# Overlapping 128-column slices for the transposes of x and attention, and an order of its own for the first batch's preparation

**Profiler page.** The page is one execution under the profiler, slowest core; times in us unless marked ns, Lnnn a source line. Parts: engine busy times, 40 slices in busy tenths (PEclk is TensorE's granted clock), DMA queues, the critical chain, the costliest instruction groups (busy, mean ns, idle before and its releaser), DMA issues.

```text
span 2957.2 us, 83101 instructions
## 1 busy us (share of the span) xinstructions
PE 2814.1 (95%) x35288; PEld 2339.8 (79%) x35288; DVE 1922.5 (65%) x4320; ACT 1426.5 (48%) x3570; POOL 226.6 (8%) x173
## 2 busy tenths in 40 slices
PE   5999999999999999999999999999999999999997
PEld 5777888887788877888787788887778888788885
DVE  2366666666766666767666666666666666676664
ACT  2355455445455445454545455544545544545543
POOL 0200000000000000000000000000000000000000
PEclk8999999999999999999999999999999999999997
DMA  6300000000000000000000000000000000000000
GB/s 195 96 8 18 20 20 20 17 7 20 19 20 20 20 6 18 18 20 21 20 7 17 18 20 20 20 12 12 18 20 20 20 18 6 20 18 20 21 8 3
DMA packets 68455, 68.16 MB, mean 23 GB/s; under 512 B 31932, under 2 KB 51100, under 8 KB 68092
## 3 DMA queue, kind: packets, MB, share of 16 engines
q1 hardware_dynamic: 68092, 62.86, 7.2%
HBM read 51.86 MB, written 10.98 MB: 21 GB/s over the span
## 4 chain that ended last, share of the span: by engine, by line
PE 87%; DVE 6%; ACT 3%; DMA 2%; issue 1%; SPq 0%; DVEq 0%; ACTq 0%
PE work L558 50%; PE work L572 9%; PE scores L730 9%; DVE qB L1089 4%; PE heads_out L767 4%; PE scores L717 4%; PE heads_out L749 4%; PE heads_out L755 3%; PE heads_out L771 2%; PE work L781 2%; DMA ip_nat<-in_ctx 2%; ACT V L812 1%; DVE kB L1083 1%; ACT attT L812 1%; DVE part L1140 1%
## 5 line engine op out<-in xcount | busy, mean ns | idle before, releaser
L1089 DVE TENSOR_REDUCE qB<-scores 112x4 fp32r<-112x16 f32 (+3 forms) x800 | 576.7, 771 | 88.8 <-PE scores L717 88.8
L912 ACT ACTIVATE prob<-scores 125x448 f32<-125x448 f32 (+1 forms) x960 | 496.9, 554 | 36.0 <-PE scores L730 34.3
L1106 DVE TENSOR_TENSOR quad<-work,quad 125x448 f32<-125x448 f32 (+1 forms) x480 | 299.8, 625 | 191.0 <-PE work L558 163.8
L558 PE MATMUL work<-prob_hi,Gh 125*125 125x448 f32 (+1 forms) x960 | 373.4, 389 | 0.0
L558 PE MATMUL work<-prob_hi,Gl 125*125 125x448 f32 (+1 forms) x960 | 350.8, 365 | 0.0
L1101 DVE SCALAR_TENSOR_TENSOR quad<-prob,prob_hi 125x448 f32<-125x448 f32 (+1 forms) x480 | 295.8, 616 | 29.1 <-ACT prob L912 27.9
L910 ACT ACTIVATE prob_hi<-scores 125x448 fp32r<-125x448 f32 (+1 forms) x480 | 267.9, 558 | 94.0 <-PE scores L730 94.0
L513 POOL TENSOR_TENSOR t_f<-t_sq,minus_half 112x16 f32<-112x16 f32 x64 | 125.3, 1959 | 2328.2 <-DVE t_sq L1114 2328.2
L812 ACT ACTIVATE khl<-work 125x320 fp32r<-125x320 f32 (+1 forms) x192 | 83.9, 437 | 338.0 <-PE work L558 338.0
L730 PE MATMUL scores<-qTA,kA 32*125 32x112 f32 (+1 forms) x3840 | 244.9, 284 | 1.6 <-ACT prob L912 1.6
L730 PEld LDWEIGHTS scores<-qTA,kA 32*125 32x125 f32 (+1 forms) x3840 | 185.8, 184 | 60.6 <-issue 44.5
(11 more groups left out here) (213 smaller groups left out, 6356.1 us busy)
## 6 DMA issues: line engine op xcount, KB each, us to landing
ctx_nat<-in_ctx SPq DMA_DIRECT2D x32, 750.0 KB
x_nat<-in_x SPq DMA_DIRECT2D x32, 140.0 KB, 8.5
out<-y_out SPq DMA_DIRECT2D x32, 140.0 KB, 2.0
v_bd<-sp_v_dram SPq DMA_DIRECT2D x32, 100.0 KB
khl<-ip_k_dram SPq DMA_DIRECT2D x32, 100.0 KB
ip_k_dram<-ip_k SPq DMA_DIRECT2D x10, 300.0 KB, 10.4
ip_nat<-in_ctx SPq DMA_DIRECT2D x10, 240.0 KB
V<-ip_v_dram SPq DMA_DIRECT2D x32, 50.0 KB
```

The lines of the kernel that those rows point to most:

```text
L558: mm = nc.tensor.matmul(dst, lhsT, rhs, start=(n == 0), stop=(n == len(pairs) - 1))
L912: nc.scalar.activation(prob[0:rows, buf, c, :].rearrange("p (h s) -> p h s", h=HG), src, ACT.Exp)\
L1089: last = v.tensor_reduce(qB[:, n * HG:(n + 1) * HG, 1, s:s + 1], scores[0:S, 0:HG, t0:t1], AX_X, ALU.max, negate=True)
L1106: v.tensor_tensor(quad[0:rows, n % 2, part, :], w[0:rows, 0:GW], quad[0:rows, n % 2, part, :], ALU.mult).then_inc(freed_dve, 1)
```

**Old kernel.**

- time, median of 3 (us): 2959.18 (2958.69 to 2962.15)
- profiled execution: its own time / its span (us): 2958.94 / 2957.2
- TensorE matmul busy (PE): 2814.1 us, 95%
- VectorE busy (DVE): 1922.5 us, 65%
- ScalarE busy (ACT): 1426.5 us, 48%
- chain that ended last, by engine: PE 87%, DVE 6%, ACT 3%, DMA 2%
- preparation of batch 0: from about 102 us of the span on

**Task.**

```python
# layer 0: text = context rows 0..370, ip = the last 4 rows
q = heads(x @ W_q);  k_t, v_t = heads(text @ W_k), heads(text @ W_v)
probs = softmax(q k_t^T * scale);  text_out = probs @ v_t
sem   = l2norm(probs @ text) @ l2norm(ip)^T
p_ip  = softmax(q k_ip^T * scale + 0.5 * sem) * spatial_mask
x1    = (text_out + p_ip @ v_ip) @ W_out + b_out + x
# layer 1: four softmaxes over rows 0..76, 77..80, 81..84, 85..374, each with its own k and v weights
y     = (sum of the four attentions of x1 @ to_q_w) @ to_out_w + to_out_b + x1
```

**Modification.** The third slice of x and of attention now covers columns 192 to 319 and so overlaps the second by 64 columns. All three slices are 128 wide, one copy evicts them, and the 64 overlapping rows meet zero rows of the weights (rows 0 to 63 of the third slice). The fills with zero of xT and attT go. AHEAD is written out as a list of its own; ORDER stays.

```diff
-KC = [(0, P), (P, P), (2 * P, C - 2 * P)]
+KC = [(0, P), (P, P), (C - P, P)]
+KC_ZERO = 3 * P - C
...
-AHEAD = [s for s in ORDER if s.endswith("'")]
+AHEAD = [
+    "xT0'", "cT.0'", "cT.1'", "cT.2'", "q0'", "k0.0'", "qAT0.0'", "k0.1'", "k0.2'", "v0.0'", "kT0.0'", "kT0.1'", "v0.1'",
+    "qAT0.1'", "kT0.2'", "kT0.3'", "kT0.4'", "nat0.0'", "k1.0txt'", "v0.2'", "nat0.1'", "G.0'", "nat0.2'", "G.1'",
+    "nat0.3'", "k1.1'", "nat0.4'", "qBT0.0'", "k1.2'", "qBT0.1'",
+]
...
-                sp.dma_start(wc[n][0:KC[2][1], 2, :], ins[name][2 * P:C, :]).then_inc(weights_in, 16)
+                sp.dma_start(wc[n][KC_ZERO:P, 2, :], ins[name][2 * P:C, :]).then_inc(weights_in, 16)
...
                     dst = xT if stem[0] == "x" else attT
-                    copy(dst[:, 0:2, :], w[:, 0:2 * S].rearrange("p (k s) -> p k s", k=2))
-                    rows = KC[2][1]
-                    copy(dst[0:rows, 2, :], w[0:rows, 2 * S:3 * S]).then_inc(freed_act, 1)
+                    copy(dst[:], w[:, 0:3 * S].rearrange("p (k s) -> p k s", k=3)).then_inc(freed_act, 1)
...
-                v.memset(xT[KC[2][1]:P, 2, :], 0.0)
                 for tile in wc.values():
-                    v.memset(tile[KC[2][1]:P, 2, :], 0.0)
+                    v.memset(tile[0:KC_ZERO, 2, :], 0.0)
...
             dve.wait_ge(sp_stored, 2 * len(SPECIAL) * 16)
-            v.memset(attT[KC[2][1]:P, 2, :], 0.0)
             link(v.memset(qB[:].bitcast(F32), 0.0))
```

**Predicted.** TensorE was taken to bound the kernel. First batch: -3.5 - 2.9 - 1.3 us, 1.3 given back, -6.4; loop: -1.6 + 0.5, -1.1; total -7.5 us, to 2951.7 us, range 2948.5 to 2956.

**Effect.** About level: a run takes 0.22% less time than it did.

| | before | after |
|---|---|---|
| median of 10 runs each (us) | 2958.93 | 2952.23 |
| range (us) | 2956.18 to 2962.15, and one of 3848.52 | 2948.88 to 2954.14 |
| profiled execution's span (us) | 2957.2 | 2951.5 |
| PE / DVE / ACT busy (us) | 2814.1 / 1922.5 / 1426.5 | 2810.5 / 1923.8 / 1421.6 |

The ratio is 0.9978, 95% interval 0.9970 to 0.9986: 4.1 to 8.9 us less. The execution of 3848.52 us lies far from all the others and is left out of the ratio.

What follows compares the result with a forecast made beforehand.

Steps and rivals of the forecast that it cites:

- The bound: Whole kernel: TensorE bounds it, busy 95% of the span; with no matmul removed, only closed waits or a kept-up clock pay.
- The idle time and the clock: Batch 0's preparation: 3.5 us idle and 2.9 us of clock from 116 to 135 us, 1.3 us of ctx_lo's wait filled.
- The waits given back: Batch 0's preparation: 1.3 us given back for short waits at the three work banks, as five kT evictions follow closely.
- the first batch: Batch 0's preparation, which happens once: 6.4 us less after 1.3 us is given back.
- Which part of the order: Batch 0's new order: q0 goes into ctx_lo's wait, projections between q0, the kT steps and the nats; 6.4 us less together.
- The single copy: Layer 0's attT eviction: one copy about 0.45 us against 0.50 for two; out0 waits for it, 1.6 us less over 32 rounds.
- The wider third slice: Third-slice transpositions: at most a little cost, 0.004 us on each of 128, so 0.5 us more.
- its case for ending slower: Third weight loads cost 3.8 us more, dense kT and nat stretch still drops the clock: 2961 us; slower at 0.03.
- The total: Whole kernel: 7.5 us less, 2951.7 us; faster by over 0.2% at 0.69, within 0.2% at 0.28.
- the rounds: Loop of 32 rounds: 1.6 us less from the single copy, 0.5 us more from the wider slice, 1.1 us less together.

**Why the prediction was right, and where two terms were wrong.**

**What caused the outcome.** The new order of batch 0's preparation brings the whole gain. With the order alone the kernel took 7.8 us less than before (ratio 0.9975, interval 0.9964 to 0.9986); with the overlapping slices and the single copy alone it took the same within the interval (1.0004, 0.9995 to 1.0013). From the preparation's first transposition to the first one of layer 0's attention it is 7.5 us less in the traces: 4.7 us of waits that TensorE no longer has, and 2.8 us that it spent at half clock.

**The bound.** The prediction said that TensorE bounds the kernel and that only waits and the clock could pay. It held: TensorE issues as many matmuls as before, and its chain share stayed at 87%.

**The idle time and the clock.** The prediction counted 3.5 us of idle time from 116 to 135 us, 2.9 us of clock and 1.3 us of TensorE's wait for ctx_lo, the low part of the split context, which held up the first product. They were the right terms and nearly the right sizes: the waits of that stretch are gone (3.5 us), the half clock is gone (2.8 us by the count of slow matmuls), and ctx_lo's wait fell from 1.9 to 0.7 us (1.2 us). Together that is 7.5 us.

**The waits given back, a term that failed.** The prediction took 1.3 us off the gain for short waits that would stay at the three PSUM work banks. None of them came on top. Two waits are left between 95 and 160 us. One is of 0.7 us and is for a bank: q's projection, now the first product, waits until the first part of ctx_lo has been computed from what stands in it. The sum had already left about that much of the 1.9 us uncounted. The other is of 1.2 us, for row maxima, and the kernel before had it too, behind the stretch that was summed. The five evictions of kT (the transposed keys), from which the prediction expected waits, cause none. So the first batch gained 7.5 us where the prediction had 6.4.

**Which part of the order.** The prediction named the projections between the nats (the steps that take scores for the row maxima) and between q0 and the kT steps, but not their shares. Putting a single projection between the first two nats of the kernel before shortened the stretch by 4.5 us in the one execution that was traced and removed the half clock there; by the medians it gained 2.3 us (interval 0.3 to 5.6). Moving q ahead alone shortened it by 1.4 us and left the half clock in place. Undoing only the separation of the nats in the changed kernel cost 4.8 us by the medians and brought it back, behind a wait of 3.1 us. So the wait of TensorE for VectorE's row maxima, a reduction of 1.70 us, is the largest single part: the wait itself (1.9 us in the kernel before), and 2 to 3 us in slower matmuls behind it. That an idle stretch is paid twice is in line with the Trainium skill, page "TensorE: Matmul & The Clock Gate", Part 1, which says that the throttled state is the default and activity releases it; the trace agrees, with 1.00 before the wait and 0.50 after it.

**The single copy, the other term that failed.** The prediction took 0.05 us of ScalarE's time from each attention transposition of layer 0, times 32, as 1.6 us of the total. ScalarE's busy time did fall (0.50 to 0.45 us a time), but what counts is the time from the copy's start to TensorE's next weight load: 177.34 - 176.79 = 0.55 us with two copies, 171.96 - 171.42 = 0.54 us with one. TensorE's waits for the transposed attention (attT) went from 6.8 to 6.7 us in the whole kernel. Two copies of 0.36 and 0.24 us ended 0.50 us after the first began, as the second overlapped the first by 0.10 us; with the changed kernel's copy split into three of 0.264 us the overlap was 0.11 us each and the wait only 0.06 us longer. The Trainium skill, page "ScalarE: Activation LUTs", section "What ACT_TABLE_LOAD costs", states that back-to-back ACTIVATEs overlap by about 93 ns; this case's 0.10 to 0.11 us agrees. And TensorE's load started 0.05 us after the end of the second, short copy but 0.09 us after the end of the single long one, which took nearly all of the 0.05 us by which the one copy is shorter than the pair.

**The wider third slice.** The prediction gave it 0.5 us over all, and up to 3.8 us in its case for ending slower. Its weight load lasts 0.14 instead of 0.11 us, but the steps behind it start as before: from the first of the three loads to the context's next load 0.26 us before, 0.25 us after. No cost of it is seen here.

**The total.** 7.5 us were predicted and 6.7 measured. That the total came so close is in part luck: the two misses, 1.1 us too little for the first batch and 0.9 us too much for the rounds (1.1 forecast, 0.2 in the traces), nearly cancelled. Between the 7.8 us of the order alone and the 6.7 us of the whole change lies 1.1 us that the intervals don't separate. Their traces differ by 3.2 us in the span (2948.3 and 2951.5 us), and 3.0 us of that lie ahead of the preparation, which began at 101.14 and 104.15 us. The four traces with the old slices began it at 101.1 to 103.7 us, the four with the new ones at 102.5 to 105.1 us; these ranges overlap, so whether the slices cost something in the loading ahead was not settled. The prediction's strongest way to end slower, a denser stretch that still idles and loses the clock, did not come true in the change. The clock did fall again as soon as the nats stood together, and even then the kernel was not slower than before (2957.05 us, ratio 0.9994, 0.9984 to 1.0003).

**What to carry to other kernels.**

When TensorE bounds the kernel, look through its one-off stages for waits behind a slow reduction or a chain of evictions, and put independent matmuls there: the gain is the wait and the half clock that may follow it. An order that is right inside a loop, where another batch's work lies between the steps, can be wrong in the first pass, where nothing lies between them. Do not price the merging of two neighbouring ScalarE copies by their busy time, but from the start of the first to the start of whoever waits for the last.

**What the runs showed of the hardware.**

Waits of equal length need not have equal effects on the clock: TensorE's wait for ctx_lo, 1.87 us right behind the 12 transpositions of the context, was followed by a half clock in the trace of the kernel with the new slices and the old order, and one of 1.86 us behind the same work was not, neither in the kernel before nor in that with a projection between the first two nats. The waits for the row maxima that were followed by a half clock, too, stood behind transpositions and one set of four scores matmuls. No run here separates the idle time from the transpositions ahead of it, so how much each counts stays open.

The kernel before took 2954.5 to 2963.2 us in its executions. The slower ones had the lower mean clock: in the 49 executions measured beside the experiments, those over 2960 us had 0.989 or 0.990, those under 2958 us 0.991 or 0.992. The wait for ctx_lo may be a part of that, at 1.6 us a time; and the start of the preparation alone lay anywhere from 101.1 to 105.1 us in the eight traces. Which of them makes the scatter was not shown.

Two neighbouring ScalarE copies overlap by 0.10 to 0.11 us, and TensorE starts 0.05 us after the end of a copy of 112 columns but 0.09 us after one of 336.

A full-width weight load of a transposition (0.138 us against 0.110 for 64 columns) cost no visible time where it overlapped the matmul ahead of it: the next load started 0.25 us after the first of the three, against 0.26.
